# Two attention stages with 8-wide heads: ones packed with the values, maxima begun earlier, division per token, stacks copied from the parts

**Profile.** One profiled execution on the slowest core, in us unless ns is written; L12 is line 12 of the kernel. 1 busy time (PEld: TensorE's weight loads), 2 busy tenths in 40 slices (PEclk: granted clock), 3 DMA queues, 4 the chain that ended last, 5 costly groups with the idle time before them and its releaser, 6 DMA issues. The chain is left out here.

```text
span 1353.7 us, 35138 instructions
## 1 busy us (share of the span) xinstructions
PE 1183.3 (87%) x13914; PEld 818.9 (60%) x13914; DVE 790.0 (58%) x1575; ACT 631.7 (47%) x1081; POOL 286.3 (21%) x307
## 2 busy tenths in 40 slices
PE   5699898798789888799886689999999999999698
PEld 2356656566356666456675456666676666666466
DVE  6578888633267778545487645555555556555322
ACT  2144443353354544343377555455544545553163
POOL 6435432010334250011364300000000000000131
PEclk9899999999799999999999899999999999998899
DMA  7543443000444442000100201111111111111101
GB/s 260 120 95 88 102 101 74 2 1 0 108 95 96 109 108 62 1 1 0 63 2 1 124 17 36 41 34 31 31 39 39 31 31 31 40 37 32 32 24 39
DMA packets 41472, 73.72 MB, mean 54 GB/s; under 512 B 8144, under 2 KB 29072, under 8 KB 37776
## 3 DMA queue, kind: packets, MB, share of 16 engines
q1 hardware_dynamic: 40880, 71.17, 21.2%
q10 hardware_dynamic: 480, 0.96, 0.2%
HBM read 40.59 MB, written 14.73 MB: 41 GB/s over the span
## 5 line engine op out<-in xcount | busy, mean ns | idle before, releaser
L569 DVE TENSOR_REDUCE top<-att_s_ps 128x8 f32<-128x1024 f32 x128 | 156.2, 1220 | 66.9 <-PE att_s_ps L706 66.9
L1732 PE MATMUL att_m_ps<-att_ht,w 128*128 128x256 f32 x512 | 121.0, 390 | 13.1 <-ACT att_ht L1567 13.1
L489 ACT ACTIVATE att_probs<-att_t_ps,all_masked_cols 128x1024 f32<-128x1024 f32 x64 | 71.3, 1115 | 114.3 <-PE att_t_ps L733 114.3
L487 ACT ACTIVATE att_probs<-att_t_ps,all_masked_cols 128x1024 f32<-128x1024 f32 x64 | 71.3, 1115 | 104.8 <-PE att_t_ps L733 104.8
L1732 PEld LDWEIGHTS att_m_ps<-att_ht,w 128*128 128x128 f32 x512 | 89.3, 189 | 36.8 <-ACT att_ht L1567 14.2
L1590 ACT ACTIVATE att_probs<-att_t_ps 128x512 f32<-128x512 f32 x128 | 71.4, 599 | 85.0 <-PE att_t_ps L1776 85.0
L1651 DVE RECIPROCAL att_recip<-att_sum_ps 128x512 f32<-128x512 f32 x32 | 107.3, 3353 | 3.8 <-PE att_sum_ps L1800 1.7
L1574 ACT COPY att_qk<-att_m_ps 128x512 f32<-128x512 f32 x128 | 75.0, 586 | 68.6 <-PE att_m_ps L1732 68.6
L1772 PEld LDWEIGHTS att_t_ps<-att_qk 64*128 64x128 f32 x1024 | 78.8, 189 | 45.5 <-issue 29.6
L1550 POOL TENSOR_TENSOR tokens<-tokens,att_gated_bias 128x256 f32 (+1 forms) x16 | 11.7, 729 | 407.4 <-DVE att_xn L303 407.4
L1772 PE MATMUL att_t_ps<-att_qk 64*128 64x128 f32 x1024 | 96.5, 307 | 0.4 <-DVE att_top_t L1635 0.4
(11 more groups left out here) (247 smaller groups left out, 2348.8 us busy)
## 6 DMA issues: line engine op xcount, KB each, us to landing
att_spread<-att_recip SPq DMA_DIRECT2D x256, 64.0 KB, 2.0
q_scratch<-att_q_parts SPq DMA_DIRECT2D x16, 384.0 KB, 3.2
k_scratch<-att_k_parts SPq DMA_DIRECT2D x16, 384.0 KB, 6.1
q_stack<-q_scratch SPq DMA_DIRECT2D x32, 192.0 KB
k_stack<-k_scratch SPq DMA_DIRECT2D x32, 192.0 KB
q_stack<-q_scratch SPq DMA_DIRECT2D x32, 128.0 KB
k_stack<-k_scratch SPq DMA_DIRECT2D x32, 128.0 KB
gates_l<-gate_scratch SPq DMA_DIRECT2D x1, 4096.0 KB, 12.0
```

The source lines that it names most:

```text
L569: nc.vector.tensor_reduce(top[n % 2][:].rearrange("p (r k) -> p r k", r=2)[:, :, QUAD * half:QUAD * (half + 1)], s_ps[:].rearrange("p (r h ...
L1732: last = nc.tensor.matmul(m_ps[i % 2][:, C * k:C * (k + 1)], m.w3[:, at:at + 128], ht[:], start=True, stop=True)
```

**Starting point.**

| | before |
|---|---|
| time, median of 3 | 1355.46 us |
| lowest to highest | 1355.43 to 1356.96 us |
| profiled execution, its own time | 1355.46 us |
| profiled execution, span | 1353.7 us |
| mean granted TensorE clock | 0.976 |
| TensorE matmul busy | 1183.3 us (87%) |
| DVE busy | 790.0 us (58%) |
| ACT busy | 631.7 us (47%) |
| GpSimd busy | 286.3 us (21%) |

**Computes.**

```python
# layers 0 and 1, for each of the 32 sequences
q = split_heads(h @ wq)          # 16 heads x 128 tokens x 8; layer 0 adds biases and rotates q and k
k = split_heads(h @ wk)
v = split_heads(h @ wv)
scores = einsum('bhqd,bhkd->bhqk', q, k) / sqrt(8)      # masked keys get -inf
attn = softmax(scores, axis=-1)
out = einsum('bhqk,bhkd->bhqd', attn, v)
x = x + merge_heads(out) @ wo + bo
```

**Change tried.** The ones stand in the same 32-column weight block as the values of a head, so that one set of matmuls gives products and sums; they go to two column blocks of `o_ps`, two heads of each quad in either. ACT copies both to SBUF, TensorE transposes them (tokens on partitions), DVE takes the reciprocal of 16 sums per token and multiplies, TensorE transposes the result back, and ACT copies it to `ot`. The first half of the scores of sequence n+2 is issued within step n. The stacks are copied from `q_parts` and `k_parts` in SBUF, one transfer per pair of parts and half; the DRAM scratch is gone. The host orders the weights to match.

```diff
-RUNS = ((0, 0, 3), (0, 1, 2), (0, 2, 1))
+TERMS = ((0, 0), (1, 1), (2, 2), (0, 1), (1, 2), (0, 2))
 KS = 64
+N_READS = 2 * len(TERMS)
 HJ = H // 2
-assert 1 + DH * sum(n for _, _, n in RUNS) <= KS
+SUM_AT = (16, 17, 0, 1)
+assert 1 + DH * len(TERMS) <= KS
...
             for p in range(3):
-                nc.gpsimd.memset(m.v_pad[p][:], 0.0)
+                nc.gpsimd.memset(m.v_pad[p][:], 0.0).then_inc(s.zero, 1)
+                pool.wait_ge(s.zero, p + 1)
+                for t in range(QUAD):
+                    at = SUM_AT[t]
+                    nc.gpsimd.memset(m.v_pad[p][:].rearrange("k b (c t) w -> k (b c) t w", t=QUAD)[:, :, t, at:at + 1], 1.0)
...
-            def rows(scratch, dst, side, done):
-                src = scratch.rearrange("s (d r j) t -> (s d) r (j t)", d=DH, r=2)
-                to = dst[:].rearrange("r j t -> r (j t)")
-                for r in range(2):
-                    row = KS * r + 1
-                    for run in RUNS:
-                        first, n = run[side], DH * run[2]
-                        sp.dma_start(to[row:row + n, :], src[DH * first:DH * first + n, r, :]).then_inc(done, 16)
-                        row += n
+                                 mask.unsqueeze(1).to_broadcast([1, HJ, G * T])).then_inc(mask_in[u % 2], 16)
+
+            def rows(parts, dst, side, done):
+                for at, term in enumerate(TERMS):
+                    for r in range(2):
+                        row = KS * r + 1 + DH * at
+                        sp.dma_start(dst[row:row + DH, :, :], parts[KS * r:KS * (r + 1), term[side], :]).then_inc(done, 16)
...
-                qs, ks = m.q_scratch[p], m.k_scratch[p]
-                if u > 1:
-                    sp.wait_ge(stack[p], 16 * n_reads * (u // 2))
-                sp.wait_ge(s.q_split, u + 1)
-                sp.dma_start(qs.rearrange("s p t -> p s t"), q_parts[:]).then_inc(s.q_out, 16)
-                if u == 0:
-                    sp.wait_ge(s.k_split, 1)
-                    sp.dma_start(ks.rearrange("s p t -> p s t"), k_parts[:]).then_inc(s.k_out, 16)
                 if u > 1:
                     sp.wait_ge(s.t_mm, 2 * G * (u - 1))
                     masks(u)
-                sp.wait_ge(s.q_out, 16 * (u + 1))
-                rows(qs, q_stack[p], 0, stack[p])
-                if u > 0:
-                    sp.wait_ge(s.k_split, u + 1)
-                    sp.dma_start(ks.rearrange("s p t -> p s t"), k_parts[:]).then_inc(s.k_out, 16)
-                sp.wait_ge(s.k_out, 16 * (u + 1))
-                rows(ks, k_stack[p], 1, stack[p])
+                sp.wait_ge(s.q_split, u + 1)
+                rows(q_parts, q_stack[p], 0, q_in[p])
+                sp.wait_ge(s.k_split, u + 1)
+                rows(k_parts, k_stack[p], 1, k_in[p])
...
-                    pool.wait_ge(out_sem, 16 * u)
+                    pool.wait_ge(read[(u - 1) % 2], 16 * N_READS * ((u - 1) // 2 + 1))
...
+            def products(n):
+                act.wait_ge(s.o_mm, n + 1)
+                if n > 1:
+                    act.wait_ge(s.o_turned, n - 1)
+                nc.scalar.copy(o_sb[n % 2][:], o_ps[:, 0:2 * T].rearrange("p (c t) -> p c t", t=T)).then_inc(s.o_sb, 1)
+
+            def by_channel(n):
+                g, b = n // G, n % G
+                act.wait_ge(s.mixed_turned, n + 1)
+                if b == 0 and g > 1:
+                    act.wait_ge(s.out_mm, g - 1)
+                nc.scalar.copy(ot[g % 2][:, T * b:T * (b + 1)], o_ps[:, 2 * T:3 * T]).then_inc(s.ot, 1)
...
+            norm(AHEAD)
             for n in range(NB):
                 k, g, b = n + AHEAD, n // G, n % G
-                if k < NB:
-                    norm(k)
                 exps(n, 0)
+                if n > 0:
+                    products(n - 1)
+                if n > 2:
+                    by_channel(n - 3)
+                if not rotate and g + 2 < NG and b == 1:
+                    evacuate(g + 2, 0)
+                exps(n, 1)
                 if k < NB:
                     modulate(k)
                 if not rotate and g + 2 < NG and b == 1:
-                    evacuate(g + 2, 0)
                     evacuate(g + 2, 1)
-                exps(n, 1)
+                if k + 1 < NB:
+                    norm(k + 1)
+            products(NB - 1)
+            for n in range(NB - 3, NB):
+                by_channel(n)
...
             def divide(n):
-                g, b = n // G, n % G
-                dve.wait_ge(s.o_mm, n + 1)
+
+                dve.wait_ge(s.o_turned, n + 1)
+                turned = tr_ps[:, 2 * T:4 * T]
+                sums = bass.AP(turned.tensor, turned.offset + SUM_AT[0],
+                               [list(turned.ap[0]), [T + SUM_AT[2] - SUM_AT[0], 2], [32, NQ], [1, 2]])
+                nc.vector.reciprocal(recip[:].rearrange("p (b c a) -> p b c a", b=2, c=NQ), sums).then_inc(s.recip, 1)
+                dve.wait_ge(s.recip, n + 1)
                 if n > 0:
-                    dve.wait_ge(s.o_free, n)
-                nc.vector.reciprocal(recip[:], o_ps[:, T:2 * T]).then_inc(s.recip, 1)
-                dve.wait_ge(s.recip, n + 1)
-                if b == 0 and g > 1:
-                    dve.wait_ge(s.out_mm, g - 1)
-                nc.vector.tensor_tensor(ot[g % 2][:, T * b:T * (b + 1)], o_ps[:, 0:T], recip[:],
-                                        ALU.mult).then_inc(s.o_free, 1)
+                    dve.wait_ge(s.mixed_turned, n)
+                for b in range(2):
+                    values_in = turned[:, T * b:T * (b + 1)].rearrange("p (c w) -> p c w", w=32)[:, :, 16 * b:16 * (b + 1)]
+                    scale = recip[:, DH * b:DH * (b + 1)].rearrange("p (c a) -> p c a", a=2)
+                    nc.vector.tensor_tensor(
+                        mixed[:, 64 * b:64 * (b + 1)].rearrange("p (c a d) -> p c a d", c=NQ, a=2),
+                        values_in.rearrange("p c (a d) -> p c a d", a=2),
+                        scale.unsqueeze(3).to_broadcast([128, NQ, 2, DH]), ALU.mult).then_inc(s.mixed, 1)
...
             for half in range(2):
                 tops(0, half)
             top_by_head(0)
+            tops(1, 0)
             for n in range(NB):
                 g, b = n // G, n % G
+                if n + 1 < NB:
+                    tops(n + 1, 1)
+                between(g, b, 1)
+                if n + 1 < NB:
+                    top_by_head(n + 1)
                 if n > 1:
                     divide(n - 2)
-                if n + 1 < NB:
-                    tops(n + 1, 0)
+                if n + 2 < NB:
+                    tops(n + 2, 0)
                 between(g, b, 0)
-                if n + 1 < NB:
-                    tops(n + 1, 1)
-                    top_by_head(n + 1)
-                between(g, b, 1)
...
             def turn_tops(n):
                 pe.wait_ge(s.s_free, 2 * n + 2)
                 if n > 0:
-                    pe.wait_ge(s.ht, min(n - 1 + AHEAD + 1, NB))
+                    pe.wait_ge(s.ht, min(n - 1 + AHEAD, NB))
+                if n > 3:
+                    pe.wait_ge(s.mixed, 2 * (n - 3))
                 nc.tensor.transpose(tr_ps[:, 0:T], top[n % 2][:], m.ident[:]).then_inc(s.top_mm, 1)
...
             def weighted(n):
+
                 pe.wait_ge(s.t_free, 2 * n + 2)
                 if n > 0:
-                    pe.wait_ge(s.o_free, n)
+                    pe.wait_ge(s.o_sb, n)
+                if n > 2:
+                    pe.wait_ge(s.ot, n - 2)
                 pe.wait_ge(s.v, n // G + 1)
                 for t in range(QUAD):
                     for c in range(NQ):
-                        h = QUAD * c + t
-                        nc.tensor.matmul(o_ps[32 * c:32 * c + 32, 0:T], v_pad[n // G % 3][:, n % G, h, :],
-                                         probs[n % 2][:, T * h:T * (h + 1)], start=t == 0, stop=t == QUAD - 1)
-
-            def sums(n, half):
-                for t in range(2 * half, 2 * half + 2):
-                    for c in range(NQ):
-                        h = QUAD * c + t
-                        last = nc.tensor.matmul(o_ps[32 * c:32 * c + 32, T:2 * T], m.ones8[:, t, :],
-                                                probs[n % 2][:, T * h:T * (h + 1)], start=t == 0, stop=t == QUAD - 1)
-                if half == 1:
-                    last.then_inc(s.o_mm, 1)
+                        h, block_at = QUAD * c + t, T * (t // 2)
+                        last = nc.tensor.matmul(o_ps[32 * c:32 * c + 32, block_at:block_at + T], v_pad[n // G % 3][:, n % G, h, :],
+                                                probs[n % 2][:, T * h:T * (h + 1)], start=t % 2 == 0, stop=t % 2 == 1)
+                last.then_inc(s.o_mm, 1)
+
+            def turn_products(n):
+                pe.wait_ge(s.ht, min(n + 2 + AHEAD, NB))
+                pe.wait_ge(s.top_t, min(n + 3, NB))
+                pe.wait_ge(s.o_sb, n + 1)
+                if n > 0:
+                    pe.wait_ge(s.mixed, 2 * n)
+                for b in range(2):
```

(136 more changed lines are left out.)

1 line of the change is left out of this document (removed).

**Predicted.** TensorE was taken to set the pace, DVE nearest behind. 0.6 us x 64 sequences gave 38 us, stage starts 8 us, less about 6 us: net 40 us, likeliest 1315 us, range 1292 to 1338 us.

**Outcome.** Change in run time: +4.1%.

| | before | after |
|---|---|---|
| time, median of 4 | 1355.55 us | 1411.89 us |
| ratio, 95% interval | | 1.0413 (1.0395 to 1.0431) |
| mean granted TensorE clock | 0.976 | 0.939 |
| TensorE matmul busy | 1183.3 us (87%) | 1164.4 us (83%) |
| DVE busy | 790.0 us | 745.6 us |

The account below looks back on a forecast made before the run.

Parts of the forecast that it names:

- the separate sums go, three transposes come, the wait for the maxima ends: TensorE, per sequence: sums save 1.28 us, transposes cost about 1.0, no idle before the maxima saves 0.34; gain 0.6 us.
- The net gain of 40 us: Whole kernel: 38 us from 64 sequences plus 8 us at stage starts, less about 6 us for tails and waits.
- DVE and ACT stay behind TensorE: Attention stages: DVE drops further behind as the reciprocal shrinks from 950 ns; ACT, about 1 us more per sequence, has room.
- Longer tails and an occasional wait at a group's edge take back about 6 us: Attention stages: longer tails and occasional waits at group edges cost about 6 us of the gain in all.
- Going around DRAM gives 3 to 5 us at the start of each stage: Stack filling: dropping the DRAM copies saves 3 to 5 us at each stage start, 8 in all; hidden in steady state.
- The strongest way to a slower kernel: Group edges: 24 late stack transfers, 4 us wait at 14 edges, transposes costing as much as sums; about 1372 us; slower 0.08.

**Why the prediction was wrong.**

The prediction said 1315 us, range 1292 to 1338, faster with a chance of 0.88; measured were 1411.89 us against 1355.55.

- **TensorE: the separate sums go, three transposes come, the wait for the maxima ends, 0.6 us per sequence. Right in mechanism, too low for the middle of a stage.** The sums cost 1.28 us per sequence before. The three transposes took 300 to 329 ns each, 0.77 us together where 1.0 was forecast, and the transpose of the maxima, with 0.34 us of idle before it earlier, had none and was itself 0.06 us shorter. That adds up to 0.91 us. Where nothing waited for the stacks, a group of four sequences took 21.3 us against 25.1 us, so 0.95 us per sequence.
- **The net gain of 40 us, without late stacks: right as a number by luck.** With all of the changed compute and the stacks never refilled after the first two groups, the kernel took 1313.3 us, against 1353.2 us of the kernel before on that chip. But the forecast was 38 us of compute spread evenly, 8 us at the starts of the stages and 6 us taken back. In the trace with half of the transfers per group, which took the same time, the ten group periods in the middle of the stages (40 of the 64 sequences) saved 37.1 us, what comes after the masks of each stage's last group 9.3 us, and the starts of the stages, up to the masks of the third group, lost 6.4 us.
- **DVE and ACT stay behind TensorE: right.** The reciprocal fell from 950 to 248 ns. ACT was busy for 20.35 of 30 us at the faster pace; its work grew by 0.57 us per sequence, not by the 1 us that was taken.
- **"Longer tails and an occasional wait at a group's edge take back about 6 us": this term failed.** TensorE waited 80.6 us for the key stack, 9.0 us of that at the starts of the two stages and 71.6 us at twelve group edges. The whole price of the late stacks is the distance from 0.9703 to 1.0413 of the time before, 0.071 x 1355 = 96 us. With only half of the transfers made in each group no group's edge waited, and the waits for the key stack came to 7.4 us, so 73 us of the 96 are the waits themselves. The rest agrees with the clock: behind a wait of 5.3 us the granted clock was 0.53, and a projection took 2.08 us instead of 1.02; the mean clock was 0.939, and 0.969 with half of the transfers. That share was not measured alone.
- **Going around DRAM gives 3 to 5 us at the start of each stage: wrong, and with the wrong sign.** The first scores of the first stage began at 62.21 us after and at 59.05 before. With only the direct stacks in the old kernel the time was 1369.7 us against 1355.7, a loss of 14 us, 7.5 us of it at the starts of the stages. What was left out is that the 24 transfers of the first fill hold the queue there too, from 42.7 to 59.3 us, where the reads of the kernel before had all been issued by 49.3 us.
- **The strongest way to a slower kernel named the right place, at too low a price.** It took 4 us of wait at 14 edges and the transposes as dear as the sums, for 1372 us with a chance of 0.08. Its own terms give about 1382 us: 56 us of waits, against gains of 22 us from the maxima and 8 us at the starts. The waits were 6.0 us at each of twelve edges and 4.5 us at each of the two starts, and the one followed above had slow matmuls behind it. The other condition was false, as the transposes took 0.77 us against 1.28 us of the sums.

The main cause: the new order needs a stack 15.2 us after it is released, where the old one needed it after 21.8 us, and the direct fill takes 20.5 us. Three things meet there. A sequence is shorter by 0.95 us, and release and use were 21.8 / 6.28 = 3.5 sequences apart, which makes 3.3 us. The first half of the scores is issued about half a step earlier: 15.2 us are 2.9 of the new sequences of 5.33 us, and the 0.6 of a sequence between the two makes the other 3.3 us of the 6.6. These two shares are an estimate from the periods. And the fill did not shrink with them but grew: 24 transfers at 0.64 us each on one queue, 15.5 us of issue alone, in place of 12 reads at 0.35 us and a 6 us wait for a write. A period is then the fill plus the work from its first use to the next release: 20.5 + 9.1 = 29.6 us. The first two are shown together by the DRAM path put back under the new order, which took 1375.0 us and waited 44.6 us; the third by the 37 us from there to 1411.9.

That the issue binds and not the bytes is shown by a pair of runs of equal bytes: 24 transfers of half width per group took 1395.5 us (one run), 12 of full width 1313.5. The second of the pair also makes half as many runs of memory; that these set the issue time is spoken against by a mask copy of 8 KB, which by its shape is 8 runs where a stack transfer is 64, and held the queue for the same 0.64 us. The Trainium skill, "DMA: Bandwidth & Descriptors", section "Issuing engines are not separate DMA queues", calls the sequencer's time to initiate a DMA "usually small relative to the DMA itself". Here it was not: issuing 12 transfers took 7.8 us, with 32 KB or with 64 KB in each, and it bound the fill.

The profile before could have told this. Its DMA queue repeated [masks, 6 reads, key write, 6 reads] in each group, and the distance from the masks to the group's first scores, 21.8 us, was barely above the 17 to 18 us of the fill. The mask copies, two for 1.28 us, showed that a small transfer could cost 0.64 us to issue; the estimate of 0.35 us from the plain reads would have given 24 x 0.35 = 8.4 us.

What stays open: why these transfers need 0.64 us to issue and the reads of whole rows 0.35 us, and whether a second queue would bring the full change to 1313 us; neither was tried. The lead of half a step was not run by itself either, so its share rests on the estimate above. The loss at the starts of the stages was seen but not taken apart.

**What to carry to other kernels.**

Before a loop is made faster, list the refills that start at a release inside it and end at a use: their slack shrinks by the saved time on every step that they span, and by every step that a use is moved forward. Here the slack of about 4 us per edge (21.8 less some 18) met a demand that moved forward by 6.6 us, and the refill, not the busiest engine, set the period. Count small transfers by their issue time as a row of the same shape shows it, and not by their bytes.

**What the runs showed of the hardware.**

- A transfer of 64 KB from SBUF to eight partitions of SBUF (64 runs of 1 KB by its shape) held the queue for 0.64 to 0.65 us, one of 32 KB (64 runs of 512 B) for 0.65 us, and a mask copy of 8 KB (8 runs) for 0.64 us; a 384 KB write to DRAM (at least 384 runs by its shape) held it for 0.38 us. So the issue time followed neither the bytes nor the number of runs.
- During these fills the DMA engines were busy for about half at most (share 0.53), and moved 100 GB/s; with transfers of half the bytes the share was 0.22 at 49 GB/s (124 to 126 us of that trace). In the kernel before, with the stacks read from DRAM and the key parts written beside them, the share reached 1.00 at 199 GB/s. The stretches, after and before:

```profile
128.00:130.00 2.00, 2.00 (x29) 1.37 (x29) 1.88 (x6) 1.29 (x3) 0.00 (x0) 1.00 0.53 100
```

```profile
142.00:144.00 2.00, 1.52 (x30) 0.81 (x19) 1.54 (x8) 1.21 (x2) 0.00 (x0) 1.00 1.00 199
```

- The Trainium skill, "DMA: Bandwidth & Descriptors", section "Why a DMA increments its semaphore by 16 and not by 1", states that a transfer runs on the largest number of engines, up to 16, that divides the slowest dimension of both sides; by that, eight destination partitions get 8 of 16, an estimate. A share of one half would fit, but no run here shows the number of engines: with half the bytes on the same eight partitions the share was 0.22. It was not what bound the fill, since half the bytes left it nearly as long (20.0 us against 20.5).
- After a wait of 5.3 us TensorE ran at the lower of its two levels (1.2 GHz) for about 6 us before it rose again:

```profile
138.00:140.00 2.00, 1.34 (x24) 1.23 (x24) 0.69 (x1) 0.00 (x0) 0.00 (x0) 0.53 0.03 8
140.00:142.00 2.00, 2.00 (x6) 0.81 (x4) 0.53 (x1) 1.11 (x1) 0.00 (x0) 0.50 0.00 0
...
144.00:146.00 2.00, 2.00 (x46) 1.77 (x49) 1.37 (x2) 0.70 (x1) 1.86 (x3) 0.77 0.00 0
```
